# A triangular inversion on VectorE by outer products, with the query masks moved to it from GpSimd

### What does this kernel compute?

```python
def _path_attention(x, Wq, Wk, Wv, Ww, Wbeta, bbeta, Wg, bg, Wo):
    ...
    def step(S, inp):
        q_t, k_t, v_t, w_t, beta_t, g_t = inp
        Sw = jnp.einsum('bhdm,bhm->bhd', S, w_t)
        S = S - beta_t[:, :, None, None] * jnp.einsum('bhd,bhm->bhdm', Sw, w_t)
        S = S + jnp.einsum('bhd,bhm->bhdm', k_t, v_t)
        q_g = q_t.reshape(B, HKV, G, D) * scale
        res = jnp.einsum('bhgd,bhdm->bhgm', q_g, S)
        res = res * jnp.exp(g_t.reshape(B, HKV, G))[..., None]
        return (S, res.reshape(B, H, D))
    _, out = jax.lax.scan(step, S0, (qs, ks_, vs, ws, bs, gs))
    out = jnp.moveaxis(out, 0, 1).reshape(B, T, H * D)
    return out @ Wo.T
```

### What was edited?

The tile `low` is made ahead of the diagonal stage, and that stage itself reads the blocks back, 16 pairs of sequence and head at a time, each after its own store. The inversion goes by finished columns: column i of the inverse, times column i of `low`, is added to all later columns, with one multiplication and one addition over 4 x (i + 1) x (31 - i) elements. GpSimd masks only `bm`; `am` is written by VectorE, which multiplies the scores in PSUM by a mask of ones, one sequence ahead of every second column. The products of the next sequence wait for this mask. ScalarE no longer copies `am`.

```diff
@@ -1263,8 +1263,11 @@
             layer_norm_block(nc, "a1_ln", K.h, xn, beside=first_loads, stats=K.stats)
             householder_projections(nc, K, xn, wkv, wwq, wbg, bbg, loads, kv, wq, bg, ss)
-        diagonal_products(nc, K, wq, bg, ss, wt, diag_dram)
-        invert_and_attend_ahead(nc, K, kv, wq, wt, diag_dram, inv_dram)
+        with Space(nc) as s2:
+            low = s2.sb("a1_low", [T, T // CK, CK, CK])
+            low_in = s2.sem("a1_low_in")
+            diagonal_products(nc, K, wq, bg, ss, wt, diag_dram, low, low_in)
+            invert_and_attend_ahead(nc, K, kv, wq, wt, low, low_in, inv_dram)
         solve_and_attend(nc, K, wo, kv, wq, wt, inv_dram)
     end_of_layer(nc)
@@ -1343,7 +1346,7 @@
                     nc.tensor.matmul(p_g[b % 2][:, 0:2 * NH], xt[:, b % 2], wbg[:], start=True, stop=True).then_inc(w_ps, 1)
-def diagonal_products(nc, K, wq, bg, ss, wt, diag_dram):
+def diagonal_products(nc, K, wq, bg, ss, wt, diag_dram, low, low_in):
     NH, DH, PER, CK = 8, 32, 4, 32
     NC = T // CK
@@ -1354,9 +1357,11 @@
         p_t = [s.ps(f"a1d_p_t{u}", [T, 4, T]) for u in range(2)]
         p_d = s.ps("a1d_p_d", [T, PER, 512])
         pd = p_d[:, :, 0:2 * CK].rearrange("t j (g i) -> t j g i", g=2)
-        norm_ready, exp_ready, bg_ready, w_ready, bw_ready, t_ps, wt_ready, d_ps, neg_ready, stored, own = (
+        norm_ready, exp_ready, bg_ready, w_ready, bw_ready, t_ps, wt_ready, d_ps, neg_ready, own = (
             s.sem("a1d_" + n) for n in ("norm_ready", "exp_ready", "bg_ready", "w_ready", "bw_ready", "t_ps", "wt_ready",
-                                        "d_ps", "neg_ready", "stored", "own"))
+                                        "d_ps", "neg_ready", "own"))
+
+        stored = [s.sem(f"a1d_stored{i}") for i in range(B // 2)]
         def heads(a):
             return a.rearrange("t (h d) -> t h d", d=DH)
@@ -1449,14 +1454,23 @@
             @block.sync
             def _(sp):
+                rows = low[:].rearrange("p n i j -> p (n i) j")
+
+                def back(i):
+                    pairs = slice(2 * NH * i, 2 * NH * i + 2 * NH)
+                    sp.wait_ge(stored[i], 16)
+                    sp.dma_start(rows[pairs], diag_dram[:, pairs].rearrange("t p c -> p t c")).then_inc(low_in, 16)
+
                 for i in range(B // 2):
                     sp.wait_ge(neg_ready, 2 * i + 2)
                     sp.dma_start(diag_dram[:, 2 * NH * i:2 * NH * i + 2 * NH],
-                                 neg[:, 2 * i:2 * i + 2].rearrange("t u h c -> t (u h) c")).then_inc(stored, 16)
-                sp.wait_ge(stored, 16 * (B // 2))
-
-
-def invert_and_attend_ahead(nc, K, kv, wq, wt, diag_dram, inv_dram):
+                                 neg[:, 2 * i:2 * i + 2].rearrange("t u h c -> t (u h) c")).then_inc(stored[i], 16)
+                    if i:
+                        back(i - 1)
+                back(B // 2 - 1)
+
+
+def invert_and_attend_ahead(nc, K, kv, wq, wt, low, low_in, inv_dram):
@@ -1467,9 +1481,7 @@
     NH, DH, PER, CK = 8, 32, 4, 32
     F = NH * DH
     NC = T // CK
-    HALF = CK // 2
     with Space(nc) as s:
-        low = s.sb("a1i_low", [T, NC, CK, CK])
         inv = s.sb("a1i_inv", [T, NC, CK, CK])
         terms = s.sb("a1i_terms", [T, NC, CK, CK])
         kvt = s.sb("a1i_kvt", [T, 2, 4, T])
@@ -1478,23 +1490,13 @@
         p_s = s.ps("a1i_p_s", [T, PER, 512])
         p_t = [s.ps(f"a1i_p_t{u}", [T, 4, T]) for u in range(2)]
         p_r = [s.ps(f"a1i_p_r{u}", [T, 2, F]) for u in range(2)]
-        low_in, inv_made, own, stored, done, t_ps, t_ready, s_ps, copied, b_ready, a_ready, r_ps, r_done = (
-            s.sem("a1i_" + n) for n in ("low_in", "inv_made", "own", "stored", "done", "t_ps", "t_ready", "s_ps", "copied",
+        inv_made, own, stored, done, t_ps, t_ready, s_ps, copied, b_ready, a_ready, r_ps, r_done = (
+            s.sem("a1i_" + n) for n in ("inv_made", "own", "stored", "done", "t_ps", "t_ready", "s_ps", "copied",
                                         "b_ready", "a_ready", "r_ps", "r_done"))
-
-        def sums(i, first, last):
-
-            shape = [T, NC, last - first, i - first]
-            return (nc.vector.tensor_tensor(out=terms[:, :, first:last, first:i], in0=inv[:, :, first:last, first:i],
-                                            in1=low[:, :, i, first:i].unsqueeze(2).to_broadcast(shape), op=ALU.mult),
-                    lambda: nc.vector.tensor_reduce(out=inv[:, :, first:last, i], in_=terms[:, :, first:last, first:i],
-                                                    axis=AX.X, op=ALU.add))
         with nc.Block() as block:
             @block.sync
             def _(sp):
-                sp.dma_start(low[:].rearrange("p n i j -> p (n i) j"), diag_dram.rearrange("t p c -> p t c")
-                             ).then_inc(low_in, 16)
                 sp.wait_ge(done, 1)
                 sp.dma_start(inv_dram, inv[:].rearrange("p n k i -> p (n k) i")).then_inc(stored, 16)
                 sp.wait_ge(stored, 16)
@@ -1513,22 +1515,32 @@
                                            pattern=[[0, NH], [1, T]], channel_multiplier=-1)
                 for b in range(B):
-                    g.wait_ge(copied, 2 * b + 1)
+                    g.wait_ge(copied, b + 1)
                     masked(bm[:, b % 2], ALU.is_gt).then_inc(b_ready, 1)
-                    g.wait_ge(copied, 2 * b + 2)
-                    masked(am[:, b % 2], ALU.is_ge).then_inc(a_ready, 1)
             @block.vector
             def _(v):
+                def masked(b):
+                    v.wait_ge(copied, b + 1)
+                    if b >= 2:
+                        v.wait_ge(r_ps, b - 1)
+                    nc.vector.tensor_tensor(am[:, b % 2].rearrange("s r j t -> s j r t"),
+                                            p_s[:, :, 2 * T:4 * T].rearrange("s j (r t) -> s j r t", r=2),
+                                            K.up_to[:].unsqueeze(1).unsqueeze(1).to_broadcast([T, PER, 2, T]),
+                                            ALU.mult).then_inc(a_ready, 1)
+
                 v.wait_ge(inv_made, NC)
-                v.wait_ge(low_in, 16)
                 chain = Own(v, own)
-                for i in range(1, CK):
-                    parts = [sums(i, first, min(i, first + HALF)) for first in range(0, i, HALF)]
-                    chain.done(parts[-1][0])
-                    for _, reduced in parts:
-                        last = reduced()
-                    chain.done(last)
+                for i in range(CK - 1):
+                    if i % 2 == 0:
+                        masked(i // 2)
+                    if i == 0:
+                        v.wait_ge(low_in, 16 * (B // 2))
+                    shape = [T, NC, i + 1, CK - 1 - i]
+                    later = (slice(None), slice(None), slice(0, i + 1), slice(i + 1, CK))
+                    chain.done(nc.vector.tensor_tensor(out=terms[later], in0=inv[:, :, 0:i + 1, i].unsqueeze(3).to_broadcast(shape),
+                                                       in1=low[:, :, i + 1:CK, i].unsqueeze(2).to_broadcast(shape), op=ALU.mult))
+                    chain.done(nc.vector.tensor_tensor(out=inv[later], in0=inv[later], in1=terms[later], op=ALU.add))
                 v.sem_inc(done, 1)
             @block.scalar
@@ -1544,10 +1556,9 @@
                     act.wait_ge(s_ps, b + 1)
                     if b >= 2:
                         act.wait_ge(r_ps, b - 1)
-                    for n, m in enumerate((bm, am)):
-                        nc.scalar.activation(m[:, b % 2].rearrange("s r j t -> s j r t"),
-                                             p_s[:, :, 2 * T * n:2 * T * n + 2 * T].rearrange("s j (r t) -> s j r t", r=2),
-                                             ACT.Copy).then_inc(copied, 1)
+                    nc.scalar.activation(bm[:, b % 2].rearrange("s r j t -> s j r t"),
+                                         p_s[:, :, 0:2 * T].rearrange("s j (r t) -> s j r t", r=2),
+                                         ACT.Copy).then_inc(copied, 1)
                 def applied(b):
                     act.wait_ge(r_ps, b + 1)
@@ -1576,7 +1587,7 @@
                 def products(b):
                     pe.wait_ge(t_ready, b + 1)
                     if b:
-                        pe.wait_ge(copied, 2 * b)
+                        pe.wait_ge(a_ready, b)
                     pe.nop(nofuse=True)
                     for r in range(2):
                         for j in range(PER):
```

### What did one profiled run look like?

How to read it: one execution, slowest core, us unless ns; L and a number is a source line. 1 busy time by engine, 2 the same in 40 slices (tenths; PEclk the granted TensorE clock), 3 DMA queues, 4 the chain that set the end, 5 groups by cost and what they waited for, 6 DMA issues and landing times. The chain is left out here.

```text
span 1635.5 us, 29435 instructions
## 1 busy us (share of the span) xinstructions
PE 959.4 (59%) x9380; PEld 749.7 (46%) x9381; DVE 857.8 (52%) x3040; ACT 476.5 (29%) x1486; POOL 539.9 (33%) x596
## 2 busy tenths in 40 slices
PE   0399656747793699993290523336513699996221
PEld 0266545624682588882160422225511377774110
DVE  3765435345399333335544266356579566774232
ACT  0222323423382222222030021121200378884000
POOL 4222204233361000000266203520000477774774
PEclk9988767969597555555595555657655799998555
DMA  5000001110300200004231121273014244453122
GB/s 174 0 0 0 0 26 42 44 35 21 86 4 1 65 12 15 12 8 120 79 103 48 42 65 32 65 246 133 28 37 79 58 129 133 134 132 85 51 53 60
DMA packets 131254, 100.61 MB, mean 62 GB/s; under 512 B 32576, under 2 KB 117440, under 8 KB 130880
## 3 DMA queue, kind: packets, MB, share of 16 engines
q1 hardware_dynamic: 115008, 66.08, 14.5%
q0 software_dynamic: 16128, 32.99, 7.9%
HBM read 72.82 MB, written 26.21 MB: 61 GB/s over the span
## 5 line engine op out<-in xcount | busy, mean ns | idle before, releaser
L1110 POOL DMA_INDIRECT L_ffn_c_og<-L_ffn_o_dram,L_ffn_dest x160 | 154.5, 966 | 112.6 <-PEq L1101 48.9
L2706 POOL DMA_INDIRECT L_ffn_x_xg<-L_ffn_xn_dram,L_ffn_who x160 | 153.0, 957 | 99.7 <-POOLq L2538 51.2
L774 POOL IOTA L_ffn_sort_iota_e<- 128x8 f32 (+1 forms) x3 | 0.4, 144 | 362.1 <-POOLq L1879 265.4
L2729 PE MATMUL L_ffn_x_p_h<-L_ffn_wgu,L_ffn_x_xgt 128*128 x320 | 100.8, 438 | 0.0
L2833 DVE SCALAR_TENSOR_TENSOR L_ffn_x_hid<-L_ffn_x_sg,L_ffn_x_gate,L_ffn_x_p_h 128x128 f32<-128x128 f32 x160 | 55.6, 348 | 53.5 <-ACT L_ffn_x_sg L2786 52.2
L1141 DVE TENSOR_TENSOR h<-h,L_ffn_c_og 128x128 f32 x96 | 28.1, 293 | 83.4 <-DMA L_ffn_c_og<-L_ffn_o_dram,L_ffn_dest 83.4
L997 POOL DMA_INDIRECT L_ffn_x_xg<-L_ffn_xn_dram,L_ffn_who x48 | 46.2, 963 | 58.8 <-POOLq L993 36.4
L1673 DVE TENSOR_TENSOR a1s_rr<-a1s_p_c,a_kv 32x128 f32<-32x128 f32 x96 | 27.0, 290 | 72.2 <-PE a1s_p_c L1767 67.6
L1726 ACT ACTIVATE a1s_uu<-a1s_p_c 32x128 f32<-32x128 f32 x128 | 32.7, 266 | 103.6 <-PE a1s_p_c L1784 103.3
L2729 PEld LDWEIGHTS L_ffn_x_p_h<-L_ffn_wgu,L_ffn_x_xgt 128*128 128x128 f32 x320 | 55.1, 192 | 13.2 <-issue 0.4
L2781 ACT ACTIVATE L_ffn_x_xgt<-L_ffn_x_p_t 128x128 f32<-128x128 f32 x160 | 32.1, 290 | 95.5 <-PE L_ffn_x_p_t L2722 95.4
(11 more groups left out here) (530 smaller groups left out, 2715.7 us busy)
## 6 DMA issues: line engine op xcount, KB each, us to landing
L_ffn_o_dram<-L_ffn_x_ob SPq DMA_DIRECT2D x104, 128.0 KB, 1.8
L_ffn_wgu<-in_L_ffn_Wg SPq DMA_DIRECT2D x1, 5120.0 KB, 18.4
L_ffn_wgu<-in_L_ffn_Wu SPq DMA_DIRECT2D x1, 5120.0 KB, 32.4
L_ffn_xn_dram<-L_ffn_xn SPq DMA_DIRECT2D x4, 1024.0 KB, 6.1
L_ffn_wd<-in_L_ffn_Wd SPq DMA_DIRECT2D x4, 1024.0 KB
L_ffn_x_xg<-L_ffn_xn_dram,L_ffn_who POOLq DMA_INDIRECT x248, 2.6
L_ffn_w2a<-in_L_ffn_W SPq DMA_DIRECT2D x5, 512.0 KB, 10.0
L_ffn_c_og<-L_ffn_o_dram,L_ffn_dest POOLq DMA_INDIRECT x160, 2.5
```

Source lines behind the costliest of these rows:

```text
L1110: g.indirect_dma_start(out=og[:, u, r, :], out_offset=None, in_=o_dram, in_offset=bass.IndirectOffsetOnAxis(ap=dest_c[:, n:n + 1], axis=0) ...
L2706: g.indirect_dma_start(out=xg[:, t % DEEP, u, :], out_offset=None, in_=xn_dram, in_offset=bass.IndirectOffsetOnAxis(ap=route.who[:, U * t ...
L2729: nc.tensor.matmul(p_h[u][:, 0:2 * H], xgt[:, t % 2, u, :], wgu[:, expert(pe, experts, t, u)].rearrange("c e n -> c (e n)"), start=True, s ...
```

### How fast was the old version?

| | us |
|---|---|
| time, median of 3 runs (lowest to highest) | 1632.86 (1632.36 to 1634.3) |
| the profiled execution: its time | 1637.33 |
| the profiled execution: span in the trace | 1635.5 |
| TensorE matmul busy (share of the span) | 959.4 (59%) |
| VectorE busy | 857.8 (52%) |
| ScalarE busy | 476.5 (29%) |
| GpSimd busy | 539.9 (33%) |

### Did it help?

The kernel needs nearly the same time, 0.42% more.

The changed kernel takes 1639.93 us, the median of 7 runs (1637.94 to 1643.12), against 1632.86 us, the median of 7 runs of the kernel before (1629.18 to 1635.87). The ratio is 1.0042, with a 95% interval from 1.0028 to 1.0056: it is slower, by about 7 us. The profiled execution of the kernel before took 1637.33 us, above its median, so the two spans (1635.5 and 1638.2 us) differ by less than the medians do.

A forecast was written before the change was run, and what follows sets the result against it. VectorE's inversion was taken to set the end: start at 437.5 plus 58 + 19 + 6 + 5 = 88 us, ending near 525, 13 us earlier. Forecast 1619 us, between 1609 and 1630; faster 0.86.

The forecast's parts named there:

- 88 us instead of 93: Inversion on VectorE: 58 us of operations, 19 of masks, 6 for selects and 5 of waits, against 93.0 us before.
- an operation costs about 0.16 us plus 1.04 ns per element: VectorE's outer products in the inversion: this rate puts 62 operations at 55.5 us, some 58 with gaps.
- The price of the masks: VectorE in the inversion: 16 added masks from PSUM, 1,024 elements and 1.2 us each, 19 us in all.
- the 6 us for selects: VectorE in the inversion: multiplications that meet GpSimd's select lengthen; with half as many selects, 6 us added.
- Waits for TensorE: VectorE in the inversion: masks wait for products of the next batch, in the first three batches and the last; some 5 us.
- one way to a slower end: Inversion: waits thin TensorE's work, matmuls stay slow, near 7 us per batch, 112 us in all, 1645 us; slower 0.07.
- the start in the trace: VectorE's start of the inverting stage: at 437.5, where the first copied scores are ready, instead of 445.08.
- The copy back pair by pair overlaps the stage before: Blocks read back during the diagonal stage: they should land before 437.5, with no cost added.
- 45.5 us for the elements: Outer products on VectorE: the part of their 55.5 us beyond the fixed 62 x 0.16 us.
- the forecast of 13 us earlier: End of the inversion: near 525 instead of 538.06, with store and solve following as before.

### Why was the prediction wrong?

**The main cause.** The prediction expected the inversion to become 5 us shorter, 88 us instead of 93, and it became 10.9 us longer, 103.9. The step that failed is "an operation costs about 0.16 us plus 1.04 ns per element", for the multiplications. That rate was read from instructions whose inner dimension runs over neighbouring elements. The multiplication of the outer product reads the finished column of `low` in steps of 128 bytes, and in these steps it takes 1.73 ns per element (1.92 us for 1,020 elements, 0.16 us of it fixed). The 31 multiplications took 46.3 us where the estimate has 31 x 0.16 + 21,824 x 1.04 ns = 27.7 us. With the blocks stored transposed, so that the same multiplication reads a row, and nothing else changed, they took 27.6 us and the kernel 1624.41 us: 15.5 us less than the changed kernel and 0.9956 (0.9938 to 0.9973) of the kernel before, where the change measured 1.0042. This one layout decides the sign.

The Trainium skill has a rule that bears on this, in "SBUF — State Buffer", section "Door 1: The DMA port swizzle": accesses that stay in a line of 16 bytes run at full rate, and one that crosses to a new line pays. By that rule each of the column's elements pays, as they lie 128 bytes apart; the runs agree where the column is long, with 1.73 to 1.80 ns against 1.04 per element in the middle of the inversion. They do not agree at the end, where a column of 3 elements cost no more than a row of 3 (0.51 us for 348 elements either way).

**The price of the masks was right, 19 us forecast and 19.6 measured.** It is the term that the saving had to pay for. The additions and the multiplications were to save 35 us against the 90.8 us of the old way (49.7 + 41.1), or 29 with the 6 us for selects, and saved 10.4.

**Selects of GpSimd beside VectorE: 6 us forecast, 9.1 measured**, by a run that leaves the select out: the additions fell from 34.1 to 27.9 us and the multiplications from 46.3 to 43.4. An operation of VectorE with two SBUF inputs that was held by a select took 0.7 to 0.95 us longer, but for one short one with 0.35; the masks, with one input in PSUM, took 1.22 to 1.23 us also where a select ran beside them. When the masks went back to GpSimd, two selects per batch, the multiplications and additions took 95.6 us instead of 80.4, and the kernel 1637.69 us. In the middle of that inversion a multiplication of 1,020 elements took 2.75 us, where it takes 1.92 alone, and the select beside it 2.84 us, where the shortest take 1.09. So the move of the masks bought back most of its own 19.6 us. The Trainium skill says in "SBUF — State Buffer", section "SBUF: two separate sides", that such a pair of instructions shares one pair of ports, which one of them holds while the other waits; these times agree with it.

**Waits for TensorE: 5 us forecast, 3.2 measured.** VectorE's waits for copied scores after its first mask are 1.74, 0.93 and 0.54 us. The prediction named one way to a slower end, in which TensorE stays at its early pace and each batch takes near 7 us. The batches did take 6.8 us on average (from 437.77 to 539.61 us in 15 of them), and the time came near the 1645 us named for it, but not for that reason. The granted clock did fall in parts of the stage, though its mean over the inversion was 0.85 in both kernels. This is the view by windows (stretch and its us; busy us and count of TensorE's matmuls, its weight loads, VectorE, ScalarE, GpSimd; the granted clock, DMA share, GB/s):

```profile
460.00:475.00 15.00, 9.19 (x236) 7.98 (x236) 14.72 (x11) 4.88 (x8) 3.32 (x2) 0.88 0.01 3
475.00:490.00 15.00, 10.79 (x224) 9.47 (x228) 14.76 (x10) 4.39 (x7) 4.22 (x2) 0.66 0.01 2
490.00:505.00 15.00, 7.50 (x179) 6.41 (x171) 14.72 (x11) 4.01 (x6) 2.85 (x3) 0.91 0.01 2
```

TensorE is busy for 7.5 to 10.8 of 15 us there, VectorE for 14.7. VectorE waited 3.2 us in all, so slower matmuls stayed hidden behind it. The kernel became slower by VectorE itself.

**The transfers pair by pair: the start in the trace was met by luck, 437.5 forecast and 437.77 measured, and it hid a loss.** "The copy back pair by pair overlaps the stage before" was priced at nothing, and that stage, which makes the diagonal blocks, went from 32.5 to 36.1 us, first to last negated block, while the stretches before it ended 4.4 us earlier in that execution. With one transfer for all blocks again it took 32.0 us, some of that at a higher granted clock, and the kernel 1641.55 us, no better. The eight transfers move the same 2 MB in four times as many packets, as this view of the DMA queues shows, of 392 to 447 us in the kernel before and of 392 to 440 us in the changed one:

```profile
DMA packets 5275, 4.38 MB, mean 80 GB/s; under 512 B 144, under 2 KB 4240, under 8 KB 5264
```

```profile
DMA packets 17672, 4.33 MB, mean 90 GB/s; under 512 B 16640, under 2 KB 16640, under 8 KB 17664
```

TensorE's idle time without a wait that the profile shows grew from 5.4 to 9.3 us in that stage. The longest stretch of it, 3.3 us before 405.18, lies in a window (400 to 405 us) whose DMA share was 1.00; with one transfer the same matmul came after 1.7 us. That its instructions came later because of those packets is argued, not shown.

**The sum.** (The forecast's 45.5 us for the elements is 45.4 by its own rate, which changes nothing.) From the forecast of 13 us earlier to the 8.0 us later of the trace: 15.8 us for the step in `low` (43.4 us of multiplications with no select to meet, less 27.6 with rows, where no select lengthened one), 3.1 for the selects, 4.7 for the later start counted from the first negated block (45.8 us after it instead of 41.1), less 1.8 for waits: 8.8 us later, against 8.0 measured. The terms come from several executions, and the 0.8 us left over is not explained.

### What carries over to other kernels?

Take a rate per element only from an instruction that walks its operands in the same steps: here the count of elements fell by over a third, and the multiplications fell only from 49.7 to 46.3 us. Where an algorithm turns from rows to columns, turn the layout with it, at the producer if that is free, as it nearly was here, where swapping the matmul's two operands left the stage at 36.5 us instead of 36.1. And price a neighbour on GpSimd by whether VectorE's instruction has two SBUF inputs: moving the masks to the critical engine removed every second select beside it, and that saved most of what they cost.

### What did the runs show of the hardware that was not expected?

- Runs of 2 or 3 elements in steps of 128 bytes, each read again for many rows, cost nothing extra; runs of 4 do. The multiplication with 348 elements in the changed kernel took 0.77 us as 3 rows of 29 steps in each of four blocks, and 0.51 us as 29 rows of 3 steps. With 448 elements, 28 rows of 4 steps, it took 1.01 us. With neighbouring elements in place of the steps the two took 0.51 and 0.62 us. Why the price begins between 3 and 4 stays open.

```profile
443.52 0.77 DVE L1541 TENSOR_TENSOR a1i_terms<-a1i_inv,a_low 128x348 f32<-128x348 f32 x1
...
533.46 1.01 DVE L1541 TENSOR_TENSOR a1i_terms<-a1i_inv,a_low 128x448 f32<-128x448 f32 x1
...
537.09 0.51 DVE L1541 TENSOR_TENSOR a1i_terms<-a1i_inv,a_low 128x348 f32<-128x348 f32 x1
```

- The blocks read back to 16 partitions at a time moved their 128-byte rows in packets under 512 bytes (16,640 such packets in that stretch, where there had been 144). The same rows for all 128 partitions in one transfer went in about 4,100 packets of 512 bytes to 2 KB. The eight took 5.4 to 7.0 us each to land, the one 13.2 us.
